# A gated cross attention and six-layer stack: a rotated loop body with moved projections, another bank for part of the MLP, and another order at the head

## What was changed

At the head, the loads of the weights by head are issued ahead of `wv` and `wo`, and have a semaphore of their own, as the mask has. The context is turned first, then the weights of q and k, the normalised x, `wv`; the k product follows, and `wo` and the parameter rows are turned behind it.

In the stack, the loop body begins half a period earlier (the second step of a pair opens the next `body`, as `q - 1`). Projections, some products of v and turns of q and k stand at other places among TensorE's calls, and the other engines' calls are moved to match. The third part of the MLP and the MLP's output go to `bank_o` in place of `bank_c`.

```
+        O_ORDER = [("out", -6), ("o", -3), ("o", -2), ("m2", -4)]
@@ sync: loads
-            sp.dma_start(wv_n[:, :], w_src[D:2 * D, :]).then_inc(s_ldw, 16)
-            sp.dma_start(wo_n[:, :], w_out[:, 0:D]).then_inc(s_ldw, 16)
             sp.wait_ge(s_zero, 1)
...
-                sp.dma_start(wq_n[at, :, :], by_head(w_tgt)[r]).then_inc(s_ldw, 16)
-                sp.dma_start(wk_n[at, :, :], by_head(w_src[0:D, :])[r]).then_inc(s_ldw, 16)
+                sp.dma_start(wq_n[at, :, :], by_head(w_tgt)[r]).then_inc(s_ldh, 16)
+                sp.dma_start(wk_n[at, :, :], by_head(w_src[0:D, :])[r]).then_inc(s_ldh, 16)
+            sp.dma_start(wv_n[:, :], w_src[D:2 * D, :]).then_inc(s_ldw, 16)
+            sp.dma_start(wo_n[:, :], w_out[:, 0:D]).then_inc(s_ldw, 16)
@@ tensor: head
-            pe.wait_ge(s_ldw, N_LDW)
-            SET = Turns([0, 1, 2], 0)
-            transposes(SET, 0, [wq_n[:, 0, :], wq_n[:, 1, :], wk_n[:, 0, 0:P], wk_n[:, 0, P:2 * P]])
...
-            turn_cross_xn(0, XPRO_T)
             for c in range(CK):
                 turn_ctx(0, c, XPRO_T)
+            pe.wait_ge(s_ldh, N_LDH)
+            transposes(XPRO_T, "wqk", [wq_n[:, 0, :], wq_n[:, 1, :], wk_n[:, 0, 0:P], wk_n[:, 0, P:2 * P]])
+            transposes(XPRO_T, "wk", [wk_n[:, 1, 0:P], wk_n[:, 1, P:2 * P]])
+            turn_cross_xn(0, XPRO_T)
+            pe.wait_ge(s_ldw, N_LDW)
+            transposes(XPRO_T, "wv", [wv_n[:, 0:P], wv_n[:, P:2 * P]])
+            copied(XPRO_T, "wk")
             cross_k(XPRO_T, XPRO_M)
+            transposes(XPRO_T, "wo", [wo_n[:, :], wu_n[:, 0, :], wu_n[:, 1, :]])
+            turn_rows(XPRO_M)
+            copied(XPRO_T, "wv")
             cross_v(XPRO_M)
@@ vector: head
-                dve.wait_ge(s_ld, N_LD)
+                dve.wait_ge(s_mask, 16)
...
             cross_masks()
+            dve.wait_ge(s_ld, N_LD)
@@ tensor: attend, project, MLP
+            def take_o(q, name, d):
...
+                if n == "o":
+                    pe.wait_ge(O_copied, 2 * q + e + 1)
+                elif n == "m2":
+                    pe.wait_ge(c_gated, q + e // 2 + 1)
+                else:
+                    pe.wait_ge(y_new, q + e // 2 + NP + 1)
...
-                due(pe, O_copied, 2 * q + d)
+                take_o(q, "o", d)
...
-                    pe.wait_ge(y_new, q + d // 2 + NP)
+                    pe.wait_ge(y_new, NP)
+                    due(pe, xn_ready, q + d // 2)
...
-                    dst, done = bank_c, mlp_c_filled
+                    take_o(q, "m2", 0)
+                    dst, done = bank_o, mlp_c_filled
```

More of the change, by code:

```diff
@@ L173, in gated_stack @@
         s_lds = sem("stack_params_loaded")
+        s_ldh = sem("cross_weights_by_head_loaded")
         s_ldw = sem("cross_weights_loaded")
+        s_mask = sem("mask_loaded")
         s_ldx = sem("x_loaded")
@@ L247, in xm_turns @@
             return ([] if first else ["out"]) + ["xo", "o0", "o1"] + after("k0", "k1") + ["o2"] + after("v0", "v1") + after("q0", "q1") + ["o3"]
-        T_SETUP, M_SETUP = 3, 2
-        N_LD = 16 * 17
-        N_LDW = 16 * 12
+        N_LD = 16 * 16
+        N_LDH = 16 * 8
+        N_LDW = 16 * 4
         N_LDS = 16 * 4
[L254 to L258, removed]
+        T_ORDER = [("x", 0), ("q0", -1), ("p0", -2), ("k0", -1), ("q1", -1), ("k1", -1), ("p1", -2), ("q0", 0),
+                   ("x", 1), ("p0", -1), ("k0", 0), ("q1", 0), ("n0", -4), ("n1", -4), ("p1", -1), ("k1", 0)]
+        O_ORDER = [("out", -6), ("o", -3), ("o", -2), ("m2", -4)]
+        A_ORDER = [("m0", -6), ("m1", -6), ("q1", -1), ("k1", -1), ("o", -3), ("v0", -1), ("q0", 0), ("k0", 0),
+                   ("v1", -1), ("q1", 0), ("k1", 0), ("o", -2), ("v0", 0), ("v1", 0), ("q0", 1), ("k0", 1)]
         def on(q, d):
@@ L326, in left @@
                 return 2 * self.after(name)
-        X_PRO_T, X_PRO_M = ["n0", "n1", "c0", "c1"], ["k0", "k1", "v0", "v1", "q0", "q1"]
+        X_PRO_T = ["c0", "c1", "wqk", "wk", "n0", "n1", "wv", "wo"]
+        X_PRO_M = ["k0", "k1", "rows", "v0", "v1", "q0", "q1"]
         XT_STEP, XM_STEP = len(xt_turns(False, False)), len(xm_turns(False, False))
-        XT_BODY = T_SETUP + len(X_PRO_T) + len(xt_turns(True, False)) - XT_STEP
-        XM_BODY = M_SETUP + len(X_PRO_M) + len(xm_turns(True, False)) - XM_STEP
+        XT_BODY = len(X_PRO_T) + len(xt_turns(True, False)) - XT_STEP
+        XM_BODY = len(X_PRO_M) + len(xm_turns(True, False)) - XM_STEP
         XT_END = XT_BODY + XT_STEP * (NG - 1) + len(xt_turns(False, True))
         XM_END = XM_BODY + XM_STEP * (NG - 1) + len(xm_turns(False, True))
-        Q_FIRST, Q_LAST = -1, 50
-        Q_LOOP = (3, 46)
+        Q_FIRST, Q_LAST = -1, 51
+        Q_LOOP = (4, 47)
         TR, AR = Ring(T_ORDER, XT_END), Ring(A_ORDER, 0)
@@ L343, in due @@
                 engine.wait_ge(semaphore, n)
-        XPRO_T, XPRO_M = Turns(X_PRO_T, T_SETUP), Turns(X_PRO_M, M_SETUP)
+        XPRO_T, XPRO_M = Turns(X_PRO_T, 0), Turns(X_PRO_M, 0)
         XEPI_M = Turns(["out"], XM_END)
         def cross_turns(g, first=False, last=False):
-            return (Turns(xt_turns(first, last), T_SETUP + len(X_PRO_T)) if first else Turns(xt_turns(first, last), XT_BODY, XT_STEP, g),
-                    Turns(xm_turns(first, last), M_SETUP + len(X_PRO_M)) if first else Turns(xm_turns(first, last), XM_BODY, XM_STEP, g))
+            return (Turns(xt_turns(first, last), len(X_PRO_T)) if first else Turns(xt_turns(first, last), XT_BODY, XT_STEP, g),
+                    Turns(xm_turns(first, last), len(X_PRO_M)) if first else Turns(xm_turns(first, last), XM_BODY, XM_STEP, g))
         MLP_ORDER = (2, 0, 1)
@@ L561, in body @@
             def body(q):
+                if on(q, -1):
+                    add_k(q, -1, 0)
+                if on(q, -1):
+                    rsqrt_k(q, -1, 0)
+                if on(q, -1):
+                    scale_k(q, -1, 0)
+                if on(q, -1):
+                    rsqrt_q(q, -1, 0)
+                if on(q, -1):
+                    add_q(q, -1, 1)
+                if on(q, -1):
+                    add_k(q, -1, 1)
+                if on(q, -1):
+                    rsqrt_k(q, -1, 1)
+                if on(q, -1):
+                    scale_k(q, -1, 1)
+                if on(q, -1):
+                    rsqrt_q(q, -1, 1)
+                if on(q, 0):
+                    add_q(q, 0, 0)
                 if on(q, 0):
@@ L571, in body @@
                     add_q(q, 0, 1)
+                if on(q, 0):
+                    add_k(q, 0, 1)
                 if on(q, -4):
                     ln_rsqrt(q - 2)
-                if on(q, 0):
-                    add_k(q, 0, 1)
                 if on(q, 0):
@@ L649, in _ @@
[L649 to L656, removed]
@@ L657, in _, with copy_rows @@
-            b1_t = bank_m[1][:, NB + 2 * L:NB + 2 * L + 2 * FC * L].rearrange("p (i c l) -> p i c l", i=2, l=L)
-            act.activation(b1c[:, :, 0:FC - 1, :], b1_t[:, :, 0:FC - 1, :], ACT.Copy)
-            act.activation(b1c[0:FS[-1], :, FC - 1, :], b1_t[0:FS[-1], :, FC - 1, :], ACT.Copy).then_inc(M_read[1], 1)
+            def copy_rows(mt):
+                b = mt.bank("rows")
+                act.wait_ge(M_filled[b], mt.after("rows"))
+                act.activation(mask_c[:, :], bank_m[b][:, 0:NB], ACT.Copy)
+                act.activation(lng[:, :], bank_m[b][:, NB:NB + L], ACT.Copy)
+                act.activation(lnb[:, :], bank_m[b][:, NB + L:NB + 2 * L], ACT.Copy)
+                b1_t = bank_m[b][:, NB + 2 * L:NB + 2 * L + 2 * FC * L].rearrange("p (i c l) -> p i c l", i=2, l=L)
+                act.activation(b1c[:, :, 0:FC - 1, :], b1_t[:, :, 0:FC - 1, :], ACT.Copy)
+                act.activation(b1c[0:FS[-1], :, FC - 1, :], b1_t[0:FS[-1], :, FC - 1, :], ACT.Copy).then_inc(M_read[b], 1)
@@ L661, in cross_exp, with copy_weights_qk @@
+            def copy_weights_qk(tt):
+                b = tt.bank("wqk")
+                act.wait_ge(T_filled[b], tt.after("wqk"))
+                act.activation(wq_t[:, :, :], bank_t[b][:, 0:256].rearrange("p (a n) -> p a n", a=2), ACT.Copy)
+                act.activation(wk_t[:, 0, :, :], bank_t[b][:, 256:512].rearrange("p (a n) -> p a n", a=2), ACT.Copy).then_inc(T_copied[b], 1)
             def cross_exp(g, u):
@@ L700, in cross_body @@
                 copy_update(3, mt)
-            copy_cross_xn(XPRO_T)
             copy_T(XPRO_T, "c0", ctxT_g[:, 0, :])
             copy_T(XPRO_T, "c1", ctxT_g[:, 1, :])
+            copy_weights_qk(XPRO_T)
+            copy_T(XPRO_T, "wk", wk_t[:, 1, :, :])
+            copy_cross_xn(XPRO_T)
+            copy_T(XPRO_T, "wv", wv_t[:, :, :])
+            copy_T(XPRO_T, "wo", wo_t[:, :, :])
+            copy_rows(XPRO_M)
+            act.wait_ge(s_ld, N_LD)
+            act.activation(th[:, :], gates[:, :], ACT.Tanh).then_inc(s_tanh, 1)
             cross_body(0, first=True)
@@ L770, in copy_xn @@
                 layer = q // NP
-                act.wait_ge(M_read[1], 1)
```

(251 more changed lines are left out.)

115 lines of the change are left out of this document (5 added, 110 removed).

## The program it belongs to

```
x = x + tanh(g_x) * cross_attention(ctx, layernorm(x), mask)      # 8 heads of 16
y = layernorm(x)
for i in range(6):
    q, k, v = split(shift_tokens(y) @ Wqkv[i])                    # 16 heads of 64
    q, k = rotary(l2norm(q) * qs[i]), rotary(l2norm(k) * ks[i])
    y = local_attention(q, k, v, window=32) @ Wo[i] + y
    a, g = split(layernorm(shift_tokens(y)) @ W1[i] + b1[i])
    y = (a * gelu(g)) @ W2[i] + b2[i] + y
return x + tanh(g_f) * y
```

## Where the time went without the edit

| | before |
|---|---|
| profiled execution | 1906.06 us, span 1904.3 us |
| busy TensorE (PE) | 1717.3 us, 90% |
| busy VectorE (DVE) | 1532.9 us, 81% |
| busy ScalarE (ACT) | 1538.2 us, 81% |
| busy GpSimd (POOL) | 1393.5 us, 73% |
| chain that ended last | PE 47%, ACT 29%, issue 17%, DVE 5% |

### Its profile

How to read it: one execution, slowest core, us unless ns; L and a number is a source line. 1 busy time by engine, 2 the same in 40 slices (tenths; PEclk the granted TensorE clock), 3 DMA queues, 4 the chain that set the end, 5 groups by cost and what they waited for, 6 DMA issues and landing times.

```text
span 1904.3 us, 79576 instructions
## 1 busy us (share of the span) xinstructions
PE 1717.3 (90%) x29908; PEld 1238.0 (65%) x29908; DVE 1532.9 (81%) x3204; ACT 1538.2 (81%) x5065; POOL 1393.5 (73%) x1094
## 2 busy tenths in 40 slices
PE   4886799999999999999999999999999999999996
PEld 3554566666666666766666666666666666666675
DVE  3875778888888888888888888888888888888883
ACT  2553788888888888888888888888888888888883
POOL 1003877878878878788888788788787887887881
PEclk9796899999999999999999999999999999999998
DMA  5000111112111012111012110111210111210111
GB/s 165 12 1 3 33 36 28 29 30 70 44 33 33 22 33 66 44 33 33 22 33 66 47 39 24 33 44 44 55 33 22 33 46 43 55 33 22 41 29 35
DMA packets 53749, 73.59 MB, mean 39 GB/s; under 512 B 9504, under 2 KB 22970, under 8 KB 53568
## 3 DMA queue, kind: packets, MB, share of 16 engines
q1 hardware_dynamic: 52524, 71.66, 13.7%
q10 hardware_dynamic: 1172, 1.21, 0.2%
HBM read 21.46 MB, written 1.05 MB: 12 GB/s over the span
## 4 chain that ended last, share of the span: by engine, by line
PE 47%; ACT 29%; issue 17%; DVE 5%; POOL 1%; DVEq 1%; ACTq 0%; POOLq 0%
PE bank L1473 20%; ACT probs L744 15%; PE bank L1454 8%; PE bank L1556 5%; PE bank L1540 4%; PE bank L1513 4%; PE bank L1595 3%; DVE mx L1117 3%; ACT oT L762 3%; ACT L789 3%; PE bank L1582 3%; ACT sq L717 2%; ACT xp L723 2%; ACT qT L728 1%; DVE uT L1182 1%
## 5 line engine op out<-in xcount | busy, mean ns | idle before, releaser
L1473 PE MATMUL bank<-wqkv,xsT 128*128 128x512 f32 x1152 | 613.6, 622 | 76.2 <-DVE uT L1182 28.6
L744 ACT ACTIVATE probs<-bank,nb,rs 128x64 f32<-128x64 f32 x1536 | 611.8, 439 | 4.3 <-DVE nb L1125 2.5
L538 POOL TENSOR_TENSOR rs<-ss,neghalf 128x8 f32<-128x8 f32 x192 | 316.4, 1648 | 95.1 <-DVE ss L1111 84.8
L744 ACT ACTIVATION_READ_ACCUMULATOR probs<-bank,nb,rs 128x1 f32 x1536 | 368.0, 240 | 0.0
L526 POOL TENSOR_TENSOR qr<-rope_t,rope_u 128x512 f32<-128x512 f32 x192 | 249.9, 1301 | 140.7 <-ACT sq L717 140.7
L717 ACT ACTIVATE sq<-bank 128x512 f32<-128x512 f32 x384 | 233.8, 609 | 104.4 <-DVE rope_u L1099 102.2
L1097 DVE TENSOR_TENSOR rope_t<-bank,tabs 128x512 f32<-128x512 f32 x384 | 262.6, 684 | 68.5 <-PE bank L1473 68.3
L550 POOL TENSOR_TENSOR rs<-ss,neghalf 128x8 f32<-128x8 f32 x192 | 316.2, 1647 | 0.0
L1473 PEld LDWEIGHTS bank<-wqkv,xsT 128*128 128x128 f32 x1152 | 178.5, 191 | 187.8 <-issue 110.1
L1108 DVE TENSOR_REDUCE ss<-sq 128x16 f32<-128x1024 f32 x192 | 233.7, 1217 | 65.3 <-ACT sq L717 61.9
L533 POOL TENSOR_TENSOR k<-rope_t,rope_u 128x512 f32<-128x512 f32 x192 | 247.9, 1291 | 35.0 <-ACT sq L717 34.9
(11 more groups left out here) (153 smaller groups left out, 3194.9 us busy)
## 6 DMA issues: line engine op xcount, KB each, us to landing
xpT<-xp SPq DMA_DIRECT2D x384, 128.0 KB, 2.4
wqkv<-in_L_ffn_Wqkv SPq DMA_DIRECT2D x36, 256.0 KB, 3.0
wo<-in_L_ffn_Wo SPq DMA_DIRECT2D x24, 128.0 KB
ctx_g<-in_ctx SPq DMA_DIRECT2D x4, 512.0 KB, 5.4
w<-in_L_ffn_W SPq DMA_DIRECT2D x6, 341.0 KB, 2.9
mask_r<-in_mask_BxS_fk ACTq DMA_DIRECT2D x1, 1024.0 KB
out<-x SPq DMA_DIRECT2D x4, 256.0 KB, 3.3
w<-in_L_ffn_W SPq DMA_DIRECT2D x6, 128.0 KB
```

Of the source, the lines that this page charges most:

```text
L538: pool.tensor_tensor(rs[:, par, g, 1, :], ss[:, g, 1, :], neghalf[:, :], ALU.pow).then_inc(k_norm, 1)
L744: ins = act.activation(probs[:, g, p, s, :], bank_s[s][:, c:c + SLOTS], ACT.Exp, bias=nb[:, g, p, s:s + 1], scale=rs[:, par, g, 0, h:h + 1 ...
L1473: pe.matmul(bank_a[b][:, :], xsT[:, d % 2, :], rhs, start=True, stop=True).then_inc(A_filled[b], 1)
```

## Expected

The prediction took TensorE to bound the stack: 1.35 us of covered gaps less 0.6 us new waiting, net 0.75 us a pair, 36 us over 48 pairs, plus some 8 us at the head, gave 1862 us, between 1828 and 1898 us.

## On the chip

The edit hardly moved the run time (-0.4%).

The changed kernel takes 1898.47 us (median of 6 runs, 1897.6 to 1900.23) against 1906.67 us before; the ratio is 0.996, with a 95% interval of 0.9946 to 0.9974. That is 8.2 us, 0.43%.

A forecast was written before the change was run, and what follows sets the result against it.

The forecast's parts named there:

- the middle one of the three outcomes: Whole kernel: the changed kernel takes the same time as before, chance 0.08; faster had 0.85, slower 0.07.
- TensorE bounds the stack, so the change can only win its gaps: Stack: TensorE is almost always busy over a 35.09 us period, so only its waits and time before the stack can be won.
- the four gaps: Stack, TensorE waits at gates 0.68, shift 0.27, attention 0.20, q product 0.51 us; covering them gives 1.35 us a pair.
- The 0.51 us wait of the q product: Stack: q product waits for the copy of v; transposes of q put in front hide about 0.43 us.
- The other gaps of the same half: Stack: shift waits 0.27 us, attention behind it 0.20 us; a whole k product before the shift covers both.
- The wait at the gates: Stack: 0.68 us wait on the gates; one group of output projections put ahead hides about 0.45 us.
- The new wait of the attention for the residual sum: Stack: MLP parts moved to the attention's bank make attention wait until the residual sum has read it, 0.6 us added.
- the forecast 0.75 us: Stack: net gain a pair, 1.35 us of covered waits less 0.6 us new waiting; 36 us over 48 pairs.
- The head's 8 us: Head: with context and head weights first, the context's k product starts some 8 us earlier, and the stack with it.
- The strongest way to the other side: Stack: ScalarE and VectorE follow moved products late, attention waits longer, 48 pairs lose 0.8 us each, 1937 us; slower had 0.07.

## Afterwards

### Why the prediction was wrong

The forecast was 1862 us, 44 us less than before: 36 us from TensorE's gaps in the stack (0.75 us in each of 48 pairs of batch rows) and 8 us from the head. Measured were 1898.47 us, outside the range of 1828 to 1898 us by half a microsecond, and 8.2 us less than before. A gain of 0.43% also belongs to the middle one of the three outcomes, which had been given 0.08.

The main cause: the pace of the stack is set by a loop through several engines, and where the forecast gaps were closed, ScalarE holds it or a chain through ScalarE is as long as TensorE's. In the stack TensorE makes the products q, k and v, and ScalarE copies them, squares them and takes the exponentials of the softmax. A pair takes 35.13 us before and 35.04 us after, on average over 36 pairs. By the chain of waits in the trace TensorE held 20.3 us of a pair before and 15.4 us after, ScalarE 12.6 and 18.2 us: work of ScalarE took the place of what TensorE lost. With 0.72 us of ScalarE's work a pair left out of the changed kernel it took 1854.41 us, 44 us less; with two of eight chunks of the output projection left out, 0.9 us of TensorE's work a pair by the estimate of 0.45 us a group, it took 1902.26 us, no less. With the stack of before behind the new head the kernel took 1898.92 us, within the spread of the whole change.

| left out | before: time, mean period | changed: time, mean period |
|---|---|---|
| nothing | 1906.67, 35.13 us | 1898.47, 35.04 us |
| projection chunks (TensorE) | 1910.19, 35.16 us | 1902.26, 35.11 us |
| row sums (ScalarE) | 1893.29, 34.89 us | 1854.41, 33.98 us |

The periods are means over 36 to 38 pairs. The kernel before, run beside its two variants, took 1907.96 us.

- "TensorE bounds the stack, so the change can only win its gaps" is the step that failed. TensorE was busy 90% of the span before, and still the kernel without a quarter of its output projection was no faster. In one half of the period ScalarE goes from the copy of one half of v to that of the other without a pause, 9.6 us in both kernels, and the q product on TensorE waits for the second copy; three of the four gaps lie in that half. In the other half TensorE did hold the pace before, but a way through ScalarE and VectorE was as long: with a projection group left out there, the next turns on TensorE waited 0.40 us for VectorE. In the changed kernel both groups left out stand where ScalarE holds the pace, so that run does not show that TensorE's work is free elsewhere; by the chain it still holds 15.4 us of each pair. The Trainium skill says in Perfetto Trace Analysis, under Identifying the Most-Contended Engine, that the busy share of matmuls is not a good measure of how close one is to the roofline. No run here measures that distance; the runs show 90% busy beside no gain from these cuts.
- The 0.51 us wait of the q product, of which 0.43 us was to be covered by the transposes put in front of it, became 0.59 us. This gap stands at the end of a stretch that ScalarE paces: TensorE arrives earlier and waits. The other gaps of the same half (0.27 and 0.20 us at the shift and the attention) were to be covered by the k product; in their place the attention waits 0.53 us for a square of ScalarE. From the v product to the q product it is 11.63 us after and 11.68 us before, though a group of projections moved out.
- The wait at the gates was covered for the most part: from the turns in front of it to the product behind it 0.70 us after and 1.28 us before, where the turns alone last 0.44 us. The new wait of the attention for the residual sum, put at 0.6 us, is 0.51 us. These two terms came about as forecast.
- The gain of the stack was hidden rather than absent. Before, a chain through TensorE and VectorE was as long as the one through ScalarE: with ScalarE relieved the kernel before still takes 1893.29 us, the changed one 1854.41 us. Less the 8 us of the head, that is about 31 us, 0.65 us a pair; by the mean periods it is 0.91 us. That the forecast 0.75 us lies between is no test of its terms, as one of the four gaps grew. The reordering shortened one of two chains of equal length.
- The head's 8 us came in the time: 7.7 us with the head alone, against the runs of before beside it (1906.57 us), with an interval from 5 to 11 us. The way there was not as forecast, so the nearness is in part luck. The k product starts 5.26 us earlier rather than 8 us, since the head weights are turned only from 16.73 us, when their loads have landed, and x and the weights of v are turned between; the first scores start 6.15 us earlier, and the first product of the stack 4.0 us, behind a stretch with a lower granted clock (0.74 against 0.79).
- The strongest way to the other side, 0.8 us lost a pair, did not come: the residual sum was no later than thought.
- Putting the copy of v ahead of the last four exponentials took the q product's wait away and made the kernel 8.8 us slower than the changed one (1907.24 us): the wait reappeared as 0.83 us at the next copies of the same engine, and the moved copy itself now waits 0.30 us for its product.
- The cut of 0.72 us of ScalarE's work shortened the period by 1.06 us, since a wait of 0.26 us at the gates went with it; 0.08 us stays open.

### What to carry to other kernels

Before summing up the gaps of the busiest engine, look at who ends each gap: a gap ended by an engine that itself runs without idle time up to there did not shrink here when work was put into it (0.51 us before, 0.59 us after); that engine's work has to be shortened. Where two chains are about equally long, a reordering that helps one shows nothing until the other is cut; leaving out a little work of each engine, one at a time, in both kernels, tells which chain holds and what the reordering was worth. Such a cut speaks only for its place: follow the chain of waits first, and cut on it.

### What was not expected of the hardware

An exponential of 128x64 with its row sum takes 0.38 us from start to start, one without about 0.29 us (1.16 us for four); the 16 sums of a step, by that difference, cost ScalarE about 1.4 us, where a copy takes about 0.5 us from start to start. With less TensorE work in the changed kernel the clock was lower: without the projection chunks the granted clock was 0.965 over the span, against 0.975 of the changed kernel. Five of 36 pairs take 35.5 us there, the others 35.0 to 35.1 us. In one of the five the granted clock is 0.50, the lower of its two levels, from 706 to 708 us, and four products take 2.78 us where they take 2.04 us in another pair; TensorE had waited 0.54 us at the shift and 0.54 us at the attention just before. That the waits brought the clock down is not shown. By the windows of the changed kernel and of that one (length, busy time and instructions of each engine, granted clock, share and rate of the DMA) the clock also differs towards the end:

```profile
1700.00:1850.00 150.00, 139.44 (x2558) 101.37 (x2556) 127.60 (x257) 130.73 (x431) 122.55 (x94) 1.00 0.11 29
```

```profile
1700.00:1850.00 150.00, 136.84 (x2418) 98.72 (x2417) 127.28 (x255) 127.42 (x410) 120.06 (x92) 0.97 0.11 29
```

The profiled executions differ by 5.8 us (spans of 1897.7 and 1903.5 us): 2.4 us over the 36 pairs, and 2.8 us in one pair near the end (38.9 against 36.1 us). The median times, 3.8 us apart, overlap in their spread.
